# Four-layer graph network: last sweep with packed bf16 spreads, scatter one half later; layer-zero sweep with columns read ahead

**Trace summary.** One profiled execution on the slowest core, in us unless ns is written; L12 is line 12 of the kernel. 1 busy time (PEld: TensorE's weight loads), 2 busy tenths in 40 slices (PEclk: granted clock), 3 DMA queues, 4 the chain that ended last, 5 costly groups with the idle time before them and its releaser, 6 DMA issues.

```text
span 3093.1 us, 78948 instructions
## 1 busy us (share of the span) xinstructions
PE 2572.2 (83%) x26124; PEld 2171.8 (70%) x26125; DVE 2338.4 (76%) x5259; ACT 1710.3 (55%) x3656; POOL 1650.1 (53%) x1586
## 2 busy tenths in 40 slices
PE   0657999997899999996768888888874888888885
PEld 0557999994688888875348888888873555555552
DVE  7767666663777777764568888888874999999995
ACT  0006777772355555540447777777762666666660
POOL 0007777771666666650036666666650566666661
PEclk9988999997899999997989999999985999999998
DMA  4003222221222211110962211222212223222220
GB/s 151 0 1 87 57 36 36 37 35 43 45 46 46 46 32 32 32 24 6 411 224 35 35 35 31 35 35 33 34 23 84 82 84 87 79 88 78 88 72 3
DMA packets 126766, 191.04 MB, mean 62 GB/s; under 512 B 44644, under 2 KB 103484, under 8 KB 122984
## 3 DMA queue, kind: packets, MB, share of 16 engines
q1 hardware_dynamic: 85032, 175.91, 18.4%
q0 software_dynamic: 41664, 14.30, 5.2%
HBM read 140.63 MB, written 49.47 MB: 61 GB/s over the span
## 4 chain that ended last, share of the span: by engine, by line
DVE 30%; PE 26%; issue 17%; POOL 9%; DMA 8%; ACT 6%; DVEq 3%; ACTq 0%; SPq 0%; POOLq 0%
PE acc L1660 13%; POOL rows L678 8%; PE acc L1640 8%; DVE rows L1564 4%; DMA rows<-x_table,gather_row 4%; DVE big L1554 4%; DVE rows L1097 3%; DVE edge_keys L1533 3%; DMA t_table<-big 3%; DVE big L1572 2%; ACT L775 2%; DVE big L1109 2%; ACT msg L803 1%; PE acc L1840 1%; PE acc L1816 1%
## 5 line engine op out<-in xcount | busy, mean ns | idle before, releaser
L1660 PE MATMUL acc<-big 128*128 128x144 bf16 (+1 forms) x10044 | 905.1, 254 | 147.5 <-DVE big L1022 110.4
L1660 PEld LDWEIGHTS acc<-big 128*128 128x128 bf16 x10044 | 791.1, 102 | 241.8 <-issue 115.5
L740 ACT ACTIVATE node_work<-count,edge_keys 128x128 bf16<-128x128 f32 x2418 | 725.7, 387 | 35.9 <-PE acc L1640 16.1
L678 POOL DMA_INDIRECT rows<-t_table,gather_row x496 | 477.3, 962 | 257.3 <-issue 131.8
L1640 PE MATMUL acc<-select,hot_lane 128*128 128x32 f32 (+2 forms) x4836 | 571.2, 277 | 26.8 <-DVE select L1227 26.7
L1640 PEld LDWEIGHTS acc<-select,hot_lane 128*128 128x128 f32 x4836 | 560.4, 194 | 33.7 <-issue 32.1
L678 POOL DMA_INDIRECT rows<-h_table,src_node x434 | 411.5, 948 | 247.4 <-issue 114.8
L746 ACT ACTIVATE hot_lane<-node_work 128x1664 f32<-128x1664 bf16 x186 | 296.1, 1592 | 424.1 <-PE acc L1640 421.9
L678 POOL DMA_INDIRECT rows<-x_table,gather_row x372 | 360.5, 969 | 307.3 <-DMA x_table<-xc 194.3
L1640 PE MATMUL acc<-big,edge_keys 128*128 128x400 bf16 x2418 | 431.6, 334 | 72.5 <-POOL edge_keys L714 72.5
L1062 DVE TENSOR_TENSOR big<-acc,hot_window 128x432 f32<-128x432 f32 (+2 forms) x496 | 295.6, 605 | 184.9 <-PE acc L1660 155.2
(11 more groups left out here) (329 smaller groups left out, 3243.0 us busy)
## 6 DMA issues: line engine op xcount, KB each, us to landing
t_table<-big SPq DMA_DIRECT2D x25, 1840.0 KB, 6.5
hot_lane<-near_rows SPq DMA_DIRECT2D x62, 416.0 KB, 4.3
hot_lane<-window_rows SPq DMA_DIRECT2D x62, 416.0 KB, 3.8
big<-lane_rows SPq DMA_DIRECT2D x62, 224.0 KB
big<-lane_rows SPq DMA_DIRECT2D x62, 192.0 KB, 3.3
big<-lane_rows SPq DMA_DIRECT2D x62, 160.0 KB
big<-rel_rows SPq DMA_DIRECT2D x62, 160.0 KB
rows<-t_table,gather_row POOLq DMA_INDIRECT x496, 2.4
```

The source lines that it names most:

```text
L678: nc.gpsimd.indirect_dma_start(out=rows[:, s, k, 0:dim], out_offset=None, in_=table, in_offset=bass.IndirectOffsetOnAxis(ap=row[:, t:t + 1 ...
L740: last = nc.scalar.activation(lane_far[:, k * P:(k + 1) * P], count[:, 0:P], ACT.Abs, scale=-1.0, bias=dst_key[:, bass.ds(g * G + k, 1)])
L1660: last = M.matmul(to[:, k - k0, :], hot_T[ph][s][c][:, k * P:(k + 1) * P], x_part[ph][i][:, c * XW[ph]:(c + 1) * XW[ph]], start=(c == 0 an ...
```

**Starting point.**

| what | value |
|---|---|
| time, median of 3 runs | 3094.02 us (3092.24 to 3097.89) |
| the profiled execution: time, span | 3094.87 us, 3093.1 us |
| busy: TensorE, VectorE, ScalarE, GpSimd | 2572.2, 2338.4, 1710.3, 1650.1 us |
| last sweep, stretch 2400 to 2700: VectorE busy, granted TensorE clock | 299.00 of 300 us, 0.98 |
| layer-zero sweep, 79 to 210: TensorE waiting on its own issue, on VectorE | 31.7 us, 14.9 us |
| load of the 16-wide edge attributes in the chain before the sweep | 19.22 us, from 56.59 |

**Reference program.**

```python
# layer zero: mean of the edge attributes by target
sums = segment_sum(edge_attr_16, dst, 3125);  out0 = sums / where(counts > 0, counts, 1)
# last layer: a message per edge, summed by SOURCE node (row = src, col = dst)
m   = silu(einsum('ei,ej,ijh->eh', x[col], edge_attr_8, W_msg_tp) * norm)
agg = segment_sum(m @ W_msg_lin * norm_lin, row, 3125)
u   = silu(einsum('ni,nh,ihk->nk', x, agg, W_upd_tp) * norm_upd) @ W_upd_lin * norm_lin
```

**Patch.** In the last sweep the message is split, before it is spread, into three bf16 parts of 16 columns a tile: ScalarE writes SiLU twice (f32 and bf16), GpSimd makes the two lower parts. ScalarE stretches the low one-hot to 128 bf16 columns a tile, and VectorE multiplies it by each part, three bf16 multiplies a half in place of one in f32. VectorE's spread of a half comes in the next half, and TensorE's addition one half later. In the layer-zero sweep two registers (runs of seven tiles) are loaded one group ahead; the relation one-hot is compared straight into its two-block place, with the block folded into the key, so that one multiply and one comparison become one comparison. The attributes are loaded at the start; the index preparation gets a second list of first nodes, its check, and shorter column arithmetic.

```diff
+RUN0 = 7
+RUNS0 = -(-G // RUN0)
@@ SyncE
+            (int_e0, tile_first0.partition_broadcast(P))
             sp.dma_start(rel_flat_i, rel_flat).then_inc(s_flat, 16)
+            sp.dma_start(big[:, :], attr16).then_inc(s_attr16, 16)
...
             sp.dma_start(rel_rows, rel_b).then_inc(s_lstored, 16)
-            sp.dma_start(big[:, :], attr16).then_inc(s_attr16, 16)
@@ GpSimd, split(q, h)
-                n = SUB[h][1] - SUB[h][0]
-                pool.wait_ge(s_spread, q + 1)
-                if not isinstance(q, int) or q >= 2:
-                    pool.wait_ge(s_used3, q - 1)
-                nc.gpsimd.tensor_tensor(rest[h][:, 0:n * P], spread[h][:, 0:n * P], upper(spread[h])[:, 0:n * P],
-                                        ALU.subtract).then_inc(s_rest, 1)
+                n = (SUB[h][1] - SUB[h][0]) * D
+                pool.wait_ge(s_silu, 2 * q + 2)
+                nc.gpsimd.tensor_tensor(left_l3[h][:, 0:n], msg_l3[h][:, 0:n], part_l3[h][0][:, 0:n], ALU.subtract
+                                        ).then_inc(s_rest, 1)
                 pool.wait_ge(s_rest, q + 1)
-                nc.gpsimd.tensor_tensor(tail[h][:, 0:n * P], rest[h][:, 0:n * P], upper(rest[h])[:, 0:n * P],
-                                        ALU.subtract).then_inc(s_tail, 1)
+                nc.gpsimd.tensor_copy(part_l3[h][1][:, 0:n], left_l3[h][:, 0:n]).then_inc(s_mid, 1)
+                pool.wait_ge(s_mid, q + 1)
+                nc.gpsimd.tensor_tensor(part_l3[h][2][:, 0:n], left_l3[h][:, 0:n], part_l3[h][1][:, 0:n], ALU.subtract
+                                        ).then_inc(s_tail, 1)
@@ ScalarE, last sweep
-                nc.scalar.activation(msg_l3[h][:, 0:n], msg_pre[h][:, 0:n], ACT.Silu,
-                                     scale=float((D * A8) ** -0.5)).then_inc(s_silu, 1)
+                for to in (msg_l3[h], part_l3[h][0]):
+                    nc.scalar.activation(to[:, 0:n], msg_pre[h][:, 0:n], ACT.Silu,
+                                         scale=float((D * A8) ** -0.5)).then_inc(s_silu, 1)
+
+            def stretch(q, h):
+                n = SUB[h][1] - SUB[h][0]
+                act.wait_ge(s_hot8, q + 1)
+                nc.scalar.copy(hot_low[h][:, 0:n * P].rearrange("p (c d) -> p c d", d=D),
+                               hot8[h][:, 0:n * LO8][:, :, None].to_broadcast([P, n * LO8, D])).then_inc(s_hotlow, 1)
...
                 silu(2 * g, 0)
+                stretch(2 * g, 0)
                 if has_next(g):
                     distance(g + 1)
                 silu(2 * g + 1, 1)
+                stretch(2 * g + 1, 1)
@@ VectorE, layer-zero sweep
-                    hot_of(blocks, 2, dst_blk0[:, at(g)])
-                    hot_of(rel_hot, R1, rel_f[:, at(g)]).then_inc(s_step["l0"], 1)
+                    hot_of(blocks, 2, dst_blk0[:, at(g)]).then_inc(s_step["l0"], 1)
+                    V.tensor_tensor(near0(s)[:, :, :, D:F0],
+                                    count[:, 0:2 * R1].rearrange("p (b r) -> p b r", r=R1)[:, None, :, :].to_broadcast([P, G, 2, R1]),
+                                    rel_f[:, at(g)][:, :, None, None].to_broadcast([P, G, 2, R1]), ALU.is_equal)
                     hot_of(hot_lane[:, s, :, 0:BN0], BN0, dst_key0[:, at(g)])
                     dve.wait_ge(s_step["l0"], g + 1)
-                    for c0, c1, val in ((0, D, attr16_sb[:, at(g), :]), (D, F0, rel_hot)):
-                        last = V.tensor_tensor(near0(s)[:, :, :, c0:c1],
-                                               blocks[:, :, :, None].to_broadcast([P, G, 2, c1 - c0]),
-                                               val[:, :, None, :].to_broadcast([P, G, 2, c1 - c0]), ALU.mult)
-                    last.then_inc(s_ready["l0"], 1)
+                    V.tensor_tensor(near0(s)[:, :, :, 0:D], blocks[:, :, :, None].to_broadcast([P, G, 2, D]),
+                                    attr16_sb[:, at(g), :][:, :, None, :].to_broadcast([P, G, 2, D]), ALU.mult
+                                    ).then_inc(s_ready["l0"], 1)
@@ VectorE, spread_out(q, h)
-                    dve.wait_ge(s_hot8, q + 1)
-                    dve.wait_ge(s_silu, q + 1)
+                    dve.wait_ge(s_hotlow, q + 1)
+                    dve.wait_ge(s_tail, q + 1)
...
-                    V.tensor_tensor(spread[h][:, 0:n * P].rearrange("p (k l d) -> p k l d", l=LO8, d=D),
-                                    hot8[h][:, 0:n * LO8].rearrange("p (k l) -> p k l", l=LO8)[:, :, :, None
...
+                    by = "p (k l d) -> p k l d"
+                    for i in range(3):
+                        last = V.tensor_tensor(spread[h][i][:, 0:n * P].rearrange(by, l=LO8, d=D),
+                                               hot_low[h][:, 0:n * P].rearrange(by, l=LO8, d=D),
+                                               part_l3[h][i][:, 0:n * D].rearrange("p (k d) -> p k d", d=D)[:, :, None, :
+                                                                                            ].to_broadcast([P, n, LO8, D]),
+                                               ALU.mult)
+                    last.then_inc(s_spread, 1)
@@ VectorE, half(q, g, h, s, i)
-                    spread_out(q, h)
+                    if not isinstance(q, int) or q >= 1:
+                        spread_out(q - 1, 1 - h)
@@ TensorE, scatter_first
+                first = [pe.alloc_register(f"first_column_l0_{k}") for k in range(RUNS0)]
+
                 def near_group(g, s, i):
-                    loads[0] += 1
-                    first = [pe.alloc_register(f"first_column_{loads[0]}_{k}") for k in range(RUNS)]
-                    pe.load(first, first_off0[0:1, bass.ds(g, 1), :])
-                    cols = [pe.snap(r, donate=True, min_val=0, max_val=BANKS_B0 * BANK - 2 * F0) for r in first]
+                    cols = [pe.snap(r, min_val=0, max_val=BANKS_B0 * BANK - 2 * F0) for r in first]
+                    if has_next(g):
+                        pe.load(first, first_off0[0:1, bass.ds(g + 1, 1), :])
@@ TensorE, last sweep
-                    pe.wait_ge(s_tail, q + 1)
+                    pe.wait_ge(s_spread, q + 1)
...
-                        for part_of in (upper(spread[h]), upper(rest[h]), tail[h]):
+                        for part_of in spread[h]:
...
-                        if not_first(g):
-                            add_by_src(2 * g + h - 2, h, 1 - s, g - 1)
+                        if h == 0 and later(g):
+                            add_by_src(2 * g - 3, 1, s, g - 2)
+                        if h == 1 and not_first(g):
+                            add_by_src(2 * g - 2, 0, 1 - s, g - 1)
```

More of the change, by code:

```diff
@@ L118, with build @@
 LD = LO8 * D
-def build(nc, x, dst, src, src_flat, dst_flat, first_flat, tile_first, attr16, attr8, rel230, rel8, m1, root1, b1, m2,
+def build(nc, x, dst, src, src_flat, dst_flat, first_flat, tile_first, tile_first0, attr16, attr8, rel230, rel8, m1, root1, b1, m2,
           root2, b2, wstack, wrel, rel_flat, wz, lin_diag, upd_diag, ulin_diag, out):
@@ L146, in build @@
         rel_f, rel230_f, dst_key, dst_blk, dst_key0, dst_blk0 = [edge_keys[:, i * T:(i + 1) * T] for i in range(6)]
-        first_off0 = sb("first_off0", [P, NG, RUNS], I32)
+        first_off0 = sb("first_off0", [P, NG, RUNS0], I32)
         select0 = sb("select0", [BN0, P + SHIFT0])
@@ L250, in build @@
                   for s in range(2)]
-        spread = [edge_keys[:, s * 2240:s * 2240 + SUB_MAX * P] for s in range(2)]
-        rest = [edge_keys[:, s * 2240 + 896:s * 2240 + 896 + SUB_MAX * P] for s in range(2)]
-        tail = [edge_keys[:, s * 2240 + 1792:s * 2240 + 1792 + SUB_MAX * P // 2].bitcast(BF16) for s in range(2)]
+        spread = [[edge_keys[:, s * 2240 + i * 448:s * 2240 + i * 448 + SUB_MAX * P // 2].bitcast(BF16) for i in range(3)]
+                  for s in range(2)]
+        hot_low = [edge_keys[:, s * 2240 + 1344:s * 2240 + 1344 + SUB_MAX * P // 2].bitcast(BF16) for s in range(2)]
+        part_l3 = [[edge_keys[:, s * 2240 + 1792 + i * 56:s * 2240 + 1848 + i * 56].bitcast(BF16) for i in range(3)]
+                   for s in range(2)]
+        left_l3 = [edge_keys[:, s * 2240 + 1960:s * 2240 + 2072] for s in range(2)]
         assert 2 * 2240 <= 6 * T
@@ L331, in build @@
         dst_flat_i = hot_flat[:, own_flat:own_flat + T].bitcast(I32)
-        first_flat_i = big[:, 0:T].bitcast(I32)
+        first_flat_i = weights_big[:, 0:T].bitcast(I32)
+        int_e0 = weights_big[:, T:2 * T].bitcast(I32)
+        assert 2 * T <= (TAB + D) // 2
         near_b = rows[:, :, :, :].rearrange("p s k d -> p (s k d)")[:, 0:T // 2].bitcast(BF16)
@@ L412, in build @@
         s_spread = sem("spread_message_ready")
-        s_rest = sem("spread_rest_ready")
-        s_tail = sem("spread_tail_ready")
+        s_rest = sem("message_rest_ready")
+        s_mid = sem("message_mid_ready")
+        s_hotlow = sem("src_low_one_hot_stretched")
+        s_tail = sem("message_low_ready")
         s_away = sem("src_block_distance_ready")
@@ L517, in _ @@
```

(52 more changed lines are left out.)

**Outcome.** Change in run time: -3.2%.

The kernel after takes 2995.34 us (2994.4 to 2997.2), the kernel before beside it 3095.95 us: 100.6 us less, a ratio of 0.9676 with a 95% interval of 0.9659 to 0.9693. The profiled execution took 2994.64 us, its span is 2992.8 us.

A forecast was written before the change was run, and what follows sets the result against it. VectorE was taken to bound the last sweep, with three engines near 9 us a group after the change. Last sweep, layer zero and start summed to 3094 - 56 - 22 - 1 = 3015 us, range 2960 to 3080.

The forecast's parts named there:

- The limit: Last sweep: VectorE, busy 299 of 300 us, bounds it; a group of 13 tiles goes from 10.21 to about 9.3 us.
- The holds: Last sweep: VectorE stands still beside GpSimd's long subtractions, 2.6 us a group; perhaps 0.5 for six short GpSimd operations after.
- The packed multiplies: Last sweep: three bf16 multiplies per half cost VectorE 2.9 us a group at twice the f32 pace, 5.6 at f32 pace.
- the forecast of 3139 us: Last sweep, slower case (chance 0.10): bf16 multiplies keep f32 pace, VectorE needs 11.3 us or more a group, kernel near 3139.
- The sum for the last sweep: VectorE's group in the last sweep: 10.2 - 1.9 - 2.6 + 2.9 = 8.6 us, plus perhaps 0.5 for holds.
- three engines near 9 us: Last sweep: TensorE busy 9.05 us a group, ScalarE about 9, VectorE 8.6 plus perhaps 0.5, so a group takes about 9.3.
- The forecast of 56 us: Last sweep: 0.9 us less a group x 62 groups gives 56 us less.
- The layer-zero sweep: Layer-zero sweep: TensorE idles about 1.2 us between groups on its own issue; 2.1 us a group becomes about 1.75, 22 less.
- the lever named first: Layer-zero sweep: registers read ahead, named with one VectorE multiply fewer for the joint 22 us less.
- The start: Kernel start: the 9.13 us attribute wait goes, about 3 us return as TensorE clears banks until 74; index arithmetic takes 2.

**Why the prediction was right.**

The main cause: in the last sweep VectorE had been standing still beside GpSimd's two long f32 subtractions a half, about 2.4 us in each group of 10.21 us, and the change took those subtractions away. The profile counts this standing still as busy time, so VectorE's 299 of 300 us did not show it; the lengths of its small instructions did. With GpSimd's subtractions made eight times narrower in the kernel before, and nothing else touched (which leaves most of the split undone), the time fell from 3093.2 to 2999.9 us, more than the 67.7 us that the last sweep's part of the change brought. The second cause is worth 30 us: TensorE keeps two column registers for a layer-zero group in place of five, which lets VectorE's shorter group set the pace.

- **The limit.** The prediction said that VectorE bounds the last sweep and that a group would go from 10.21 to about 9.3 us. It went to 9.23, with VectorE busy, holds included, 299 of 300 us before and 200 of 200 after.
- **The holds.** This is the time that VectorE loses beside GpSimd's work. It was put at 2.6 us a group. Start to start, the two small one-hots went from 1.57 to 0.24 us, the target one-hot from 0.93 to 0.56 and the six source one-hots from 2.12 to 1.40: 2.42 us. The Trainium skill ("SBUF — State Buffer", "SBUF: two separate sides") says that VectorE and GpSimd share one pair of ports as an exclusive lock, which a VectorE operation with two SBUF inputs (against a GpSimd operation that reads SBUF) or in a two-port mode needs, and that the loser waits until the other's instruction ends. The traces agree for VectorE: the 48-wide one-hot with two SBUF inputs took 1.03 us beside GpSimd and 0.20 without, while the reduction with one input took 0.94 and 0.95.
- **The packed multiplies.** The three bf16 multiplies a half that replace one in f32 were put at 2.9 us a group, twice the f32 pace (half of the 5.6 us at the f32 pace is 2.8), and 0.5 us more for holds; they took 3.30 us with their holds, 0.1 us better than that sum. The pace was open in the trace before. With one operand read as f32 they took 6.06 us and the kernel 3180.8 us: this is the way in which the change would have been slower, and the forecast of 3139 us for it was too mild. The Trainium skill ("VectorE: DVE Perf Modes", "What auto-detection actually checks") gives two-source operations their double pace only if every tensor is 16-bit with step one; the f32 run bears that out. Taken alone the packed multiplies cost VectorE 1.43 us a group more than the two f32 multiplies that they replace (1.87 us). They pay because they let the split be done on 16 columns a tile instead of 128.
- **The sum for the last sweep.** 10.21 - 1.87 - 2.42 + 3.30 = 9.22 us, so these three terms account for the group's 9.23. The prediction's own terms gave 9.1; it then went to 9.3 because three engines near 9 us would hold each other up. That step was not needed: TensorE's 9.05 us of busy time a group was taken for its floor, but with short subtractions TensorE ran the same matmuls in 8.68 us a group. The forecast of 56 us became 63.5 in the last layer's stretch of the traces (0.98 us x 62 groups is 61 of them), or 67.7 by subtracting the times of the kernels.
- **The delay of one half.** The prediction gave it no price. With spread and addition put back into their own half the kernel took 3109.7 us in one run: without the delay the change loses 114 us and is 17 us slower than no change, as VectorE waits up to 1.41 us in a half for SiLU, ScalarE's stretching of the one-hot and GpSimd's parts.
- **The layer-zero sweep.** The forecast was 22 us, from registers read ahead and one VectorE multiply fewer; the whole layer-zero part alone measured 30.1 us (3063.0 against 3093.2 us). That the number came near was in part luck, for the lever named first did nothing: loading the registers in their own group changed nothing (2996.6 us). With five registers in place of two the kernel took 3026.1 us, though VectorE's group stayed short. TensorE's issue between groups was the limit, as the prediction said, but fewer registers shorten it, not an earlier load. VectorE's shorter steps pay only together with that: by the rows of before, where a VectorE group that did not wait for TensorE took 1.93 us against 1.70 after, they carry, as an estimate, up to 14 of the 30 us, which no run separates. Whether the loads themselves or the address instructions of each run of tiles take TensorE's time was not separated either.
- **The start.** The prediction let about 3 us come back from the wait for the attributes and 2 be spent on added index arithmetic, a net of 1 us. The 9.13 us wait is gone, and VectorE starts 4.6 us earlier, but TensorE's first addition comes at 76.77 in place of 77.73 us. It follows directly on TensorE's clearing of its banks, which starts at 70.00 in place of 66.64 us, behind the longer index preparation. The net of 1 us was right; both terms were somewhat larger than put.

So 100.6 us came where 79 were forecast: about 12 more in the last sweep by subtraction (7.5 by the traces), about 7 more in layer zero, and the rest within the 3 to 6 us by which the unchanged message layers differ between traces.

**What to carry to other kernels.**

When a small VectorE instruction takes five times as long as it does elsewhere, look at what GpSimd was doing: if both end together, move or shrink GpSimd's work before speeding up VectorE's. Narrowing the data before it was spread won here even though VectorE then did more multiplies; it needed every operand in 16 bits (an f32 operand: 3180.8 us) and a step of delay that hid the longer chain (without it: 3109.7 us). In a loop with short matmul groups, count the registers that the group needs: going back from two to five cost 29.5 us here, loading them earlier gained nothing.

**What the runs showed of the hardware that was not expected.**

The holding works in both directions, and unevenly. In the kernel after, GpSimd's 96-wide f32 subtraction started 0.07 us after the first of three packed multiplies of VectorE, each with two SBUF inputs, took 1.84 us and ended only after the last of them. With spread and addition put back into their own half, the same instruction met VectorE's source one-hots and took 0.36 us:

```profile
2701.61 1.69 DVE L1602 TENSOR_SCALAR big<-count_c,src_blk 128x400 bf16<-128x400 bf16 x6
...
2702.27 0.36 POOL L718 TENSOR_TENSOR edge_keys<-msg,edge_keys 128x96 f32<-128x96 f32 x1 [4.21 <-ACT edge_keys L813]
```

In the other half of the kernel after, a 112-wide subtraction beside three packed multiplies took 0.61 us, against 0.40 where VectorE was idle; why one waits for all three multiplies and the other does not, no run here shows. GpSimd's six operations of a group took 4.16 us in the kernel after and 2.20 us with spread and addition in their own half. So about half of GpSimd's busy time in the sweep after (90 us in 200) is waiting, and its busy share there does not tell how much work it has.
